# One matmul for f and g, and a new order of GpSimd's products and VectorE's statistics in the prefix stage

## The diff under test

In prepare the weights of f and g become one array, f in columns 0 to 47 and g in columns 64 to 111, with zeros between. In project one matmul makes both, one copy rounds both, and the two remainders read their part of the rows. In the prefix, POOL multiplies tile j - 1 by e ahead of the remainder of tile j - 2 in all slots but tt == 1, and DVE makes the statistics of group n + 3 at tt == 3 in place of those of group n + 2 at tt == 0.

```diff
@@ prepare
-    p.wf = p.const("wf", [C, PARTS * D])
-    p.wg = p.const("wg", [C, PARTS * D])
+    p.UPPER = P // 2
+    p.wfg = p.const("wfg", [C, p.UPPER + PARTS * D])
...
+            nc.vector.memset(p.wfg[:, PARTS * D:p.UPPER], 0.0)
...
+                nc.scalar.mul(p.wfg[:, first:first + D], wq[:], -1.0 if part < 2 else 1.0)
+                nc.scalar.mul(p.wfg[:, p.UPPER + first:p.UPPER + first + D], wk[:], -1.0 if part % 2 == 0 else 1.0)
@@ project, PE
                 pe.wait_ge(f_split, n + 1)
-                nc.tensor.matmul(f_ps[i][0:R, :], p.wf[:], xt[i][:], start=True, stop=True).then_inc(f_made, 1)
                 pe.wait_ge(g_split, n + 1)
-                nc.tensor.matmul(g_ps[i][0:R, :], p.wg[:], xt[i][:], start=True, stop=True).then_inc(g_made, 1)
+                nc.tensor.matmul(fg_ps[i][0:p.UPPER + R, :], p.wfg[:], xt[i][:], start=True, stop=True).then_inc(fg_made, 1)
@@ project, DVE
-                dve.wait_ge(f_made, n + 1)
-                nc.vector.tensor_copy(f_high[i][:], f_ps[i][0:R, :]).then_inc(f_rounded, 1)
-                dve.wait_ge(g_made, n + 1)
-                nc.vector.tensor_copy(g_high[i][:], g_ps[i][0:R, :]).then_inc(g_rounded, 1)
-                dve.wait_ge(f_rounded, n + 1)
+                dve.wait_ge(fg_made, n + 1)
+                nc.vector.tensor_copy(high[i][:], fg_ps[i][0:p.UPPER + R, :]).then_inc(fg_rounded, 1)
+                dve.wait_ge(fg_rounded, n + 1)
                 dve.wait_ge(f_stored[i], DMA * (half + 1))
-                nc.vector.scalar_tensor_tensor(f_rows[i][0:R, :], f_ps[i][0:R, :], p.low_f[:], plain(f_high[i][:]),
+                nc.vector.scalar_tensor_tensor(f_rows[i][0:R, :], fg_ps[i][0:R, :], p.low_f[:], plain(high[i][0:R, :]),
                                                ALU.mult, ALU.subtract).then_inc(f_split, 1)
-                dve.wait_ge(g_rounded, n + 1)
...
                 nc.vector.scalar_tensor_tensor(
-                    rows, g_ps[i][0:R, :].rearrange("r (t q) -> r t q", q=P), p.low_g[:],
-                    plain(g_high[i][:]).rearrange("r (t q) -> r t q", q=P), ALU.mult, ALU.subtract).then_inc(g_split, 1)
+                    rows, fg_ps[i][G_ROWS, :].rearrange("r (t q) -> r t q", q=P), p.low_g[G_ROWS, :],
+                    plain(high[i][G_ROWS, :]).rearrange("r (t q) -> r t q", q=P), ALU.mult, ALU.subtract).then_inc(g_split, 1)
@@ prefix, POOL
                 if tt == 1 and is_group(n + 2):
                     deviation(n + 2)
+                if is_tile(j - 1) and tt != 1:
+                    multiply_e(j - 1)
                 if is_tile(j - 2):
                     split_ve(j - 2)
-                if is_tile(j - 1):
+                if is_tile(j - 1) and tt == 1:
                     multiply_e(j - 1)
@@ prefix, DVE
             def measure(m):
                 dve.wait_ge(y_in_loaded[m % 2], DMA * (m // 2 + 1))
+                wait(dve, "stats_made", m)
...
-                if tt == 0 and is_group(n + 2) and n + 2 > 0:
-                    measure(n + 2)
-                    aggregate(n + 2)
+                if tt == 3 and is_group(n + 3) and n + 3 > 0:
+                    measure(n + 3)
+                    aggregate(n + 3)
```

More of the change, by code:

```diff
@@ L77, in prepare @@
     p.ones = p.const("ones", [P, P])
-    p.wf = p.const("wf", [C, PARTS * D])
-    p.wg = p.const("wg", [C, PARTS * D])
+    p.UPPER = P // 2
+    p.wfg = p.const("wfg", [C, p.UPPER + PARTS * D])
     p.wv = p.const("wv", [C, C])
     p.low_f = p.const("low_f", [PARTS * D, 1])
-    p.low_g = p.const("low_g", [PARTS * D, 1])
+    p.low_g = p.const("low_g", [p.UPPER + PARTS * D, 1])
     p.gamma = p.const("gamma", [P, 1])
@@ L88, in prepare @@
         steps = sb("steps", [PARTS * D, 3])
+        low = sb("low", [PARTS * D, 1])
         loaded = p.sem("prep_loaded")
@@ L118, in _ @@
             nc.vector.tensor_copy(p.low_f[:], steps[:, 1:2])
-            nc.vector.tensor_tensor(p.low_g[:], steps[:, 0:1], steps[:, 1:2], ALU.subtract).then_inc(stepped, 1)
+            nc.vector.memset(p.wfg[:, PARTS * D:p.UPPER], 0.0)
+            nc.vector.tensor_tensor(low[:], steps[:, 0:1], steps[:, 1:2], ALU.subtract).then_inc(stepped, 1)
             dve.wait_ge(stepped, 1)
-            nc.vector.tensor_tensor(p.low_g[:], p.low_g[:], steps[:, 2:3], ALU.add)
+            nc.vector.tensor_tensor(low[:], low[:], steps[:, 2:3], ALU.add).then_inc(stepped, 1)
+            dve.wait_ge(stepped, 2)
+            nc.vector.tensor_copy(p.low_g[p.UPPER:p.UPPER + PARTS * D, :], low[:])
         @block.scalar
@@ L127, in _ @@
             for part in range(PARTS):
-                cols = slice(part * D, (part + 1) * D)
-                nc.scalar.mul(p.wf[:, cols], wq[:], -1.0 if part < 2 else 1.0)
-                nc.scalar.mul(p.wg[:, cols], wk[:], -1.0 if part % 2 == 0 else 1.0)
+                first = part * D
+                nc.scalar.mul(p.wfg[:, first:first + D], wq[:], -1.0 if part < 2 else 1.0)
+                nc.scalar.mul(p.wfg[:, p.UPPER + first:p.UPPER + first + D], wk[:], -1.0 if part % 2 == 0 else 1.0)
 def project(p):
@@ L145, in project @@
         xt = [sb(f"xt{i}", [P, BANK]) for i in range(2)]
-        f_high = [sb(f"f_high{i}", [R, BANK], F32R) for i in range(2)]
-        g_high = [sb(f"g_high{i}", [R, BANK], F32R) for i in range(2)]
+        high = [sb(f"fg_high{i}", [p.UPPER + R, BANK], F32R) for i in range(2)]
         f_rows = [sb(f"f_rows{i}", [KR, BANK], F32R) for i in range(2)]
         hv = [sb(f"hv{i}", [P, BANK]) for i in range(2)]
-        g_rows = sb("g_rows", [R, B * N], F32R)
+        g_rows = sb("g_rows", [p.UPPER + R, B * N], F32R)
+        G_ROWS = slice(p.UPPER, p.UPPER + R)
         xt_ps = [ps(f"xt_ps{i}", [P, BANK]) for i in range(2)]
-        f_ps = [ps(f"f_ps{i}", [P, BANK]) for i in range(2)]
-        g_ps = [ps(f"g_ps{i}", [P, BANK]) for i in range(2)]
+        fg_ps = [ps(f"fg_ps{i}", [P, BANK]) for i in range(2)]
         hv_ps = [ps(f"hv_ps{i}", [P, BANK]) for i in range(2)]
@@ L157, in project @@
         xt_ready = p.sem("xt_ready")
-        f_made, g_made, hv_made = p.sem("f_made"), p.sem("g_made"), p.sem("hv_made")
-        f_rounded, g_rounded = p.sem("f_rounded"), p.sem("g_rounded")
+        fg_made, hv_made = p.sem("fg_made"), p.sem("hv_made")
+        fg_rounded = p.sem("fg_rounded")
         f_split, g_split = p.sem("f_split"), p.sem("g_split")
@@ L197, in store_g @@
                 sp.wait_ge(g_split, done((b + 1) * CHUNKS - 1))
-                sp.dma_start(p.g_d[:, bass.ds(at, N)], plain(g_rows[:, bass.ds(at, N)])).then_inc(g_stored, DMA)
+                sp.dma_start(p.g_d[:, bass.ds(at, N)], plain(g_rows[G_ROWS, bass.ds(at, N)])).then_inc(g_stored, DMA)
             load(0)
@@ L242, in run @@
             def run(n, i, half):
-                dve.wait_ge(f_made, n + 1)
-                nc.vector.tensor_copy(f_high[i][:], f_ps[i][0:R, :]).then_inc(f_rounded, 1)
-                dve.wait_ge(g_made, n + 1)
-                nc.vector.tensor_copy(g_high[i][:], g_ps[i][0:R, :]).then_inc(g_rounded, 1)
-                dve.wait_ge(f_rounded, n + 1)
+                dve.wait_ge(fg_made, n + 1)
+                nc.vector.tensor_copy(high[i][:], fg_ps[i][0:p.UPPER + R, :]).then_inc(fg_rounded, 1)
+                dve.wait_ge(fg_rounded, n + 1)
                 dve.wait_ge(f_stored[i], DMA * (half + 1))
-                nc.vector.scalar_tensor_tensor(f_rows[i][0:R, :], f_ps[i][0:R, :], p.low_f[:], plain(f_high[i][:]),
+                nc.vector.scalar_tensor_tensor(f_rows[i][0:R, :], fg_ps[i][0:R, :], p.low_f[:], plain(high[i][0:R, :]),
                                                ALU.mult, ALU.subtract).then_inc(f_split, 1)
-                dve.wait_ge(g_rounded, n + 1)
                 b, c = n // CHUNKS, n % CHUNKS
-                rows = g_rows[0:R, bass.ds(b * N, N)].rearrange("r (q t) -> r t q", t=p.NT)
+                rows = g_rows[G_ROWS, bass.ds(b * N, N)].rearrange("r (q t) -> r t q", t=p.NT)
                 rows = rows[:, bass.ds(c * TILES, TILES), :]
                 nc.vector.scalar_tensor_tensor(
-                    rows, g_ps[i][0:R, :].rearrange("r (t q) -> r t q", q=P), p.low_g[:],
-                    plain(g_high[i][:]).rearrange("r (t q) -> r t q", q=P), ALU.mult, ALU.subtract).then_inc(g_split, 1)
+                    rows, fg_ps[i][G_ROWS, :].rearrange("r (t q) -> r t q", q=P), p.low_g[G_ROWS, :],
+                    plain(high[i][G_ROWS, :]).rearrange("r (t q) -> r t q", q=P), ALU.mult, ALU.subtract).then_inc(g_split, 1)
             chunks(dve, run)
```

## What the kernel has to compute

```python
xf = x.reshape(b, n, c)                      # b=4, n=4096, c=128
f = jnp.einsum('bnc,cd->bnd', xf, Wq)        # d=16
g = jnp.einsum('bnc,cd->bnd', xf, Wk)
hv = jnp.einsum('bnc,ce->bne', xf, Wv)
scores = jnp.einsum('bnd,bmd->bnm', f, g)
...
t = t + _L1_attn_ref(_ln_t(t), L1_attn_W_kv, L1_attn_q_proj)
...
def _L1_attn_ref(x, W_kv, q_proj):           # 8 heads
    kv = jnp.einsum('btd,ed->bte', x, W_kv).reshape(b, t, h, d, 2)
    kv = jax.nn.silu(kv)
    k, v = (kv[..., 0], kv[..., 1])
    s = jnp.einsum('hd,bthd->bth', q_proj, k)
    m_A = jax.lax.cummax(s, axis=1)
    exp_scores = jnp.exp(s - m_A)
    u_A = jnp.cumsum(exp_scores, axis=1)
    w_A = jnp.cumsum(exp_scores[..., None] * v, axis=1)
    output = w_A / u_A[..., None]
    return output.mean(axis=2)
```

## The kernel as it stood

| | |
|---|---|
| device time, median of 3 runs | 2612.82 us (2612.07 to 2612.88) |
| profiled execution | 2611.57 us |
| its span | 2609.6 us |
| PE busy over the span | 2411.3 us (92%) |
| DVE, POOL, ACT busy | 1790.2 (69%), 1546.1 (59%), 1242.4 us (48%) |
| project, from 60 to 90 us, 30 us: PE, DVE, ACT busy | 27.83, 25.45, 10.26 us |
| the same stretch: DMA engines busy, rate | 0.71, 201 GB/s |
| prefix, from 1800 to 1900 us, 100 us: PE, DVE, ACT, POOL busy | 97.77, 87.28, 78.82, 86.97 us |
| prefix, one group to the next (starts of t_var, 1797.00 and 1820.22) | 23.22 us |
| project's f_rows and g_rows on DVE | 0.73 and 1.09 us each |
| hv_ps after g_ps on PE | 83.77 after 82.82 us |
| prefix, statistics of a group on DVE (stats, moments) | 0.86 and 0.38 us |
| prefix, one product v_sb on POOL | 1.90 us |
| prefix, POOL idle before ve_low where ACT's ve_high releases it | 1.16 us in most slots |

### Its profile

One profiled execution on the slowest core, in us unless ns is written; L12 is line 12 of the kernel. 1 busy time (PEld: TensorE's weight loads), 2 busy tenths in 40 slices (PEclk: granted clock), 3 DMA queues, 4 the chain that ended last, 5 costly groups with the idle time before them and its releaser, 6 DMA issues. The chain is left out here.

```text
span 2609.6 us, 32556 instructions
## 1 busy us (share of the span) xinstructions
PE 2411.3 (92%) x9620; PEld 1282.6 (49%) x9620; DVE 1790.2 (69%) x2236; ACT 1242.4 (48%) x1615; POOL 1546.1 (59%) x906
## 2 busy tenths in 40 slices
PE   8869999999999999999999967999999999987674
PEld 4424444444444444444444325676676767753454
DVE  7775666766676666766676334888888888879213
ACT  3304334334433434333433426777777777746320
POOL 0006666666666666666666644888888888875000
PEclk9959999999999999999999988999999999988895
DMA  5622221222222222222132211111111111003378
GB/s 163 192 59 67 76 80 57 75 77 80 61 69 80 81 69 61 74 80 77 52 84 63 61 53 35 28 36 37 36 36 28 36 37 36 28 23 130 134 261 263
DMA packets 174388, 200.70 MB, mean 77 GB/s; under 512 B 23433, under 2 KB 108241, under 8 KB 172561
## 3 DMA queue, kind: packets, MB, share of 16 engines
q1 hardware_dynamic: 150080, 178.76, 23.6%
q10 hardware_dynamic: 24208, 20.72, 2.6%
HBM read 159.18 MB, written 40.11 MB: 76 GB/s over the span
## 5 line engine op out<-in xcount | busy, mean ns | idle before, releaser
L492 PE MATMUL att<-probs,hv_tiles 128*128 128x512 f32 x2048 | 1018.9, 619 | 0.0
L579 ACT ACTIVATE probs<-scores 128x1024 f32<-128x1024 f32 x512 | 524.5, 1025 | 862.0 <-PE scores L487 862.0
L613 DVE TENSOR_REDUCE part_max<-side 128x1 f32<-128x1024 f32 x494 | 604.2, 1223 | 417.3 <-PE side L469 417.3
L605 POOL TENSOR_TENSOR sums<-sums,pair_sum 128x1024 f32<-128x1024 f32 x128 | 301.6, 2356 | 441.3 <-DVE pair_sum L631 441.3
L602 POOL TENSOR_TENSOR sums<-sums,probs 128x1024 f32<-128x1024 f32 x224 | 527.9, 2357 | 22.0 <-ACT probs L579 0.5
L492 PEld LDWEIGHTS att<-probs,hv_tiles 128*128 128x128 f32 x2048 | 347.4, 189 | 372.9 <-issue 372.0
L994 POOL TENSOR_TENSOR ve_low<-v_sb,ve_high 128x1024 fp32r<-128x1024 f32 x128 | 308.5, 2410 | 89.8 <-ACT ve_high L938 89.8
L1070 DVE TENSOR_REDUCE t_all<-parts 128x128 f32<-128x1152 f32 x128 | 289.2, 2259 | 3.3
L487 PEld LDWEIGHTS scores<-g_cols,f_tiles 50*128 50x128 f32 x1024 | 95.5, 183 | 390.3 <-issue 366.5
L487 PE MATMUL scores<-g_cols,f_tiles 50*128 50x512 f32 x1024 | 258.1, 500 | 2.1 <-DVE part_max L613 1.4
L989 POOL TENSOR_TENSOR v_sb<-v_sb,e_tok 128x1024 f32<-128x1024 f32 x128 | 243.3, 1901 | 2.8 <-ACT e_tok L950 2.8
(11 more groups left out here) (163 smaller groups left out, 3037.8 us busy)
## 6 DMA issues: line engine op xcount, KB each, us to landing
hv_tiles<-hv_scratch SPq DMA_DIRECT2D x128, 256.0 KB
w_sb<-in_L_ffn_weight SPq DMA_DIRECT2D x32, 1024.0 KB, 7.8
f_tiles<-f_scratch SPq DMA_DIRECT2D x256, 100.0 KB
f_all<-f_scratch SPq DMA_DIRECT2D x32, 384.0 KB, 6.4
xin<-in_x SPq DMA_DIRECT2D x32, 256.0 KB, 3.1
hv_scratch<-hv ACTq DMA_DIRECT2D x32, 256.0 KB, 3.6
x_res<-in_x SPq DMA_DIRECT2D x16, 512.0 KB, 4.8
y_scratch<-y_out SPq DMA_DIRECT2D x16, 512.0 KB, 5.2
```

The lines of the kernel that those rows point to most:

```text
L492: done = nc.tensor.matmul(att[i][:, BANKS[h]], hv_tiles[slot][:, s * P:(s + 1) * P], probs[s][:, BANKS[h]], start=first, stop=final)
L579: nc.scalar.activation(probs[s][:], scores[:], ACT.Exp).then_inc(exped, 1)
L605: nc.gpsimd.tensor_tensor(sums[i][:], sums[i][:], pair_sum[:], ALU.add).then_inc(summed, 1)
L613: nc.vector.tensor_reduce(part_max[at // SET][:, at % SET, c:c + 1], source[:], AX.X, ALU.max).then_inc(side_free, 1)
```

## A guess before measuring

The prediction took PE to set the projection's pace, with DVE close behind, and a chain from ACT to ve_low to hold the prefix. It summed 2612.8 - 20 - 1 + 0.5 to about 2593 us, range 2580 to 2606.

## Timing with the edit

Faster: a run takes 0.71% less time than it did.

The changed kernel takes 2594.31 us (median of 4 runs, 2590.98 to 2594.90) where the kernel before takes 2612.45 us (4 runs, 2611.13 to 2612.88): a ratio of 0.9929, with a 95% interval of 0.9912 to 0.9946, or 18 us less. The profiled execution has a span of 2589.3 us, 20.3 us under the 2609.6 us of before; it is the shortest of the four (2590.98 us), so the trace shows 2 us more than the medians do.

What follows compares the result with a forecast made beforehand.

Steps and rivals of the forecast that it cites:

- 2612.8 - 20 - 1 + 0.5: Whole kernel: time before, less 20 us for the projection and 1 us for the prefix, plus 0.5 us for added preparation.
- PE as what sets the pace: Projection before the change: PE starts one chunk every 3.37 us, and DVE fills most of the same time.
- The step of 2.75 us a chunk: Projection after: PE needs 2.42 us, DVE 2.5 us; with waits for loads, stores and splits, 2.75 us a chunk.
- 32 x 0.62 = 20 us: Projection: 0.62 us saved on each of 32 chunks, 20 us in all.
- The prefix in steady state: Prefix: PE's eu_row wait, 0.41 us a group, on paper 13 us, would become a ve_low wait 0.4 us later.
- The back-to-back work of POOL: Prefix: two products and a remainder in a row on POOL, 6.2 us, about PE's slot, may cost 0.1 us a group.
- -1 us for the prefix: Whole prefix, from moved statistics and POOL's new order: 1 us less, between -12 and +4 us.

## Afterwards

### Why the prediction was right in its sum, and where its steps missed

The forecast was 2593 us in a range of 2580 to 2606, faster with a chance of 0.92; the kernel takes 2594.3 us. Several steps were off, and part of the errors cancelled. The terms as written (2612.8 - 20 - 1 + 0.5) give 2592.3, not 2593.

**Main cause: the projection.** The time fell from 2612.5 to 2594.3 us because a chunk of the projection now takes 2.70 us in place of 3.37 us. With the projection's part alone the kernel took 2594.0 us, ratio 0.9928 where the whole change has 0.9929. The forecast had put 20 us on this part; the last g_rows, the projection's last VectorE row, starts 16.7 us earlier in the traces.

**What in the projection gives it.** The forecast named PE as what sets the pace, with VectorE just behind. That reading of before was right: from 16 to 50 us PE has no idle time, and VectorE waits for PE twice a chunk, 0.16 us before f_high, as in this row, and 0.18 us before g_high:

```profile
83.02 0.68 DVE L244 CAST f_high<-f_ps 48x512 fp32r<-48x512 f32 x1 [0.16 <-PE f_ps L223]
```

But a matmul less did not help by itself: with one matmul and two copies the kernel took 2610.9 us against 2610.2, no gain at all, because VectorE's two copies and two remainders, now on one shared tile, then take 3.35 us a chunk. In this form the matmul's 0.95 us on PE is worth nothing without the copy's 0.7 us on VectorE. That the copy alone, beside two matmuls, would not help either is only argued, from PE being busy 34.00 of those 34 us; it was not run. Nor was one matmul with two copies into tiles of their own.

**The step of 2.75 us a chunk.** The number was near (2.70), the reason was wrong. The forecast summed VectorE to 2.5 us and added waits for transfers. VectorE's three operations take 0.69 + 0.74 + 1.12 = 2.55 us, and with some 0.15 us between them, most of it ahead of f_rows, they are the 2.70 us. When the remainder of g was made 0.36 us shorter, by writing it without a stride, the step fell to 2.48 us and the kernel to 2587.2 us. The DMA engines did not set the step: they were 0.73 busy at 238 GB/s from 16 to 44 us, not 0.9 or more. The forecast had scaled up 0.71, which belongs to a stretch with a store of g in it; from 16 to 44 us before, they were 0.60 busy.

**The term that was mis-sized: 32 x 0.62 = 20 us.** It was laid out with the ordinary step of before, 3.37, and one step of after for all chunks. Between the first and the last f_rows (VectorE's remainder of f, one a chunk) there are 31 steps. Before, they took 108.96 us, 4.5 us above 31 x 3.37; after, 93.67 us, 10.1 us above 31 x 2.695. So the ordinary steps gave 20.9 us, and stalls, which are steps well above the ordinary one, took 5.6 us back; the earlier start of the first chunk gave the rest (1.4 us), most of it scatter, as the same start comes at 14.1 and 14.2 us in two other kernels with the old projection and at 15.3 us in the trace of before. The stalls follow the stores of g: steps of 4.39, 4.44 and 5.20 us became 5.77, 5.68 and 4.98 us, each further above the ordinary step than before. When those stores were issued after all loads, 28 steps ran at 2.71 us without a stall, and the last three took 19.7 us; the kernel took 2593.4 us. So the stores make the stalls. Why these are longer now is only argued: faster chunks have less slack to hide the same stores in. The pace is not all of it, as with one matmul and two copies the step is 3.36 us, and the 31 steps still lie 6.6 us above 31 ordinary ones. The size also varies between traces: three kernels with the changed projection took 93.7, 93.9 and 97.0 us for these 31 steps.

**The prefix in steady state: right.** The forecast said that the 0.41 us a group for which PE waited on eu_row would come back as a wait for ve_low, because a chain of ScalarE ends last in slot tt == 1. It did: 31 groups took 713.2 us after 713.0, PE waited 15.5 us for ve_low in 25 groups, and with the statistics moved alone the kernel took 2610.7 us against 2611.8, with the same exchange of waits. The wait grew more than forecast, to 0.62 us where 0.4 was said. The chain itself is shown too: with the two table loads left out and a plain addition in place of the exponential, a group fell from 23.0 to 22.12 us and the kernel to 2564.8 us. A load takes 1.28 us in the trace, and after the first of a group the next activation starts 1.30 us after the load's start. The Trainium skill, page "ScalarE: Activation LUTs", section "What ACT_TABLE_LOAD costs", gives 1283 ns for the load, which the trace confirms, and a drain of about 1380 ns beside it, about 2.66 us for a switch. The trace shows no such drain after the load (1781.84 to 1783.14 us), nor before it (the silu ahead ends at 1781.82), so here a switch costs the 1.3 us.

**The back-to-back work of POOL, feared at 0.1 us a group: not there.** With POOL's new order alone two products and a remainder do stand back to back (1921.22 to 1927.33 us, 6.1 us), and the group stays at 23.0 us.

**The prefix's filling: missed.** The forecast had -1 us for the prefix and no word on its filling. POOL's new order shortens the filling by 2.8 us: from the first product of v with e to the first t_var it takes 37.0 to 37.1 us in the three kernels with the old order and 34.2 to 34.3 us in those with the new one that keep the exponential. The traces of before and after differ by 4.5 us there; the rest of it lies ahead of the first product (44.0 and 42.3 us) and is scatter, as the same stretch took 41.9 us in a kernel with the old order. At its start products of v are ready before e and two of them go in a row, with POOL's idle time falling from 2.27 to 0.42 us. The new order alone brought the kernel to 2609.3 us, ratio 0.9987 (0.9978 to 0.9997). In the whole change this cannot be told from the scatter of a few runs: the projection's part alone is as fast.

So 3.3 us too much for the projection and some 2 us too little for the filling partly cancelled, which is luck, and the fall from 2612.5 to 2594.3 us is the projection's.

### What to carry to other kernels

Where two engines stand close to the same step, a saving on one of them can be worth nothing: here a matmul less gave nothing until a copy fell away too. Before pricing a merge, sum each engine's operations of the new form from start to start, with the gaps between them: VectorE's three are 2.55 us by their durations and 2.70 us by their starts. A visible wait on the bounding engine is worth its time only if no other chain into a later instruction ends at nearly the same moment: here 0.41 us of waiting moved 3.4 us on, from the pick (1804.11 us before) to the next w_ps (1807.48), and grew to 0.62. And bursts of stores can cost more in a stage that runs faster: the 31 steps lay 4.5 us above the ordinary ones in the slower projection and 10.1 us in the faster one.

### What the runs showed that was not expected

- A matmul with 112 columns of weights takes as long as one with 48: fg_ps has a median of 593 ns for each of its two passes where g_ps had 592 ns, so PE got g for the time of f. Likewise a copy of 112 partitions takes 0.69 us, one of 48 takes 0.68.
- The same four operations of VectorE follow at other distances when both halves lie in one tile. The two-copies kernel has 0.71 to 0.73 us from a copy to what follows it; before, with f and g in tiles of their own, f_rows started 0.61 us after g_high (83.88 to 84.49). With these distances two copies cost 3.35 us and not the 3.0 expected. Whether the shared tile makes them, and how, was not tried.
- Writing the same 48 x 512 values with a stride of 32 elements takes 1.12 us, and in order 0.76 us.
- The granted clock of PE was 1.00 in the projection before, and 0.94 from 30 to 90 us after, in the stretch with the stalls. From 52.7 to 55 us it was 0.50, the lower of its two levels (1.2 and 2.4 GHz), after PE had stood idle for 2.55 us at the first stall, and the hv_ps matmuls there took 1.91 us in place of 1.05. With the stores of g issued after all loads, and so no stall in that stretch, it was 1.00 from 30 to 90 us.
